# Relative attention: who copies the raw relative products out of PSUM

**Trace summary.** The page is one execution under the profiler, slowest core; times in us unless marked ns, Lnnn a source line. Parts: engine busy times, 40 slices in busy tenths (PEclk is TensorE's granted clock), DMA queues, the critical chain, the costliest instruction groups (busy, mean ns, idle before and its releaser), DMA issues. The chain is left out here.

```text
span 2630.7 us, 53024 instructions
## 1 busy us (share of the span) xinstructions
PE 1942.7 (74%) x16852; PEld 1574.8 (60%) x16852; DVE 1571.5 (60%) x6123; ACT 1328.3 (50%) x3128; POOL 1042.3 (40%) x1280
## 2 busy tenths in 40 slices
PE   6788888888885896888758888598996685776100
PEld 6455555555554795777647777488885684665100
DVE  2488888888886572111168997488887571111455
ACT  3688888888882322444348887344442103544000
POOL 1233333333330314555378885222221105555564
PEclk9799999999996798999979999799998557999555
DMA  6799989898982103454312221000000203554123
GB/s 210 258 315 296 305 296 297 299 296 299 299 298 83 59 1 98 139 142 142 108 42 51 60 60 44 18 1 1 1 1 21 76 1 121 157 156 139 47 64 81
DMA packets 198094, 353.97 MB, mean 135 GB/s; under 512 B 25280, under 2 KB 145856, under 8 KB 196800
## 3 DMA queue, kind: packets, MB, share of 16 engines
q1 hardware_dynamic: 140752, 294.77, 34.6%
q0 software_dynamic: 17664, 36.21, 5.6%
q10 hardware_dynamic: 39408, 19.60, 2.4%
HBM read 165.87 MB, written 145.52 MB: 118 GB/s over the span
## 5 line engine op out<-in xcount | busy, mean ns | idle before, releaser
L1357 POOL DMA_INDIRECT moe_route_rows_sb<-tokens,moe_taken x296 | 280.3, 947 | 343.3 <-PE moe_route_bank L1406 162.0
L668 POOL TENSOR_SCALAR_AFFINE_SELECT attend_raw_relative<-attend_raw_relative 128x508 f32<-128x508 f32 x256 | 161.5, 655 | 531.5 <-ACT attend_raw_relative L504 531.5
L1519 DVE COPY moe_route_y<-moe_route_bank 128x128 f32<-128x128 f32 x296 | 86.4, 292 | 460.8 <-issue 248.6
L1415 PE MATMUL moe_route_bank<-moe_route_rows_t,moe_route_w_now 128*128 128x128 f32 x1184 | 208.2, 300 | 138.2 <-issue 132.7
L424 PE MATMUL attend_turn_bank<-ident,attend_score 128*128 128x128 f32 x1536 | 241.6, 284 | 70.6 <-DVE attend_heads L589 50.0
L1415 PEld LDWEIGHTS moe_route_bank<-moe_route_rows_t,moe_route_w_now 128*128 128x128 f32 x1184 | 162.0, 197 | 197.1 <-issue 196.3
L504 ACT COPY attend_raw_relative<-attend_rel_bank 128x768 f32<-128x768 f32 x256 | 205.4, 803 | 113.8 <-PE attend_rel_bank L397 104.8
L424 PEld LDWEIGHTS attend_turn_bank<-ident,attend_score 128*128 128x128 f32 x1536 | 166.1, 141 | 151.4 <-DVE attend_heads L589 65.2
L510 ACT ACTIVATE attend_prob_t<-attend_turn_bank 128x384 f32<-128x384 f32 x512 | 229.6, 489 | 34.0 <-PE attend_turn_bank L424 33.8
L568 DVE CUSTOM_DVE_ANT_0 attend_score<-attend_score_bank,attend_relative 128x128 f32<-128x128 f32 x512 | 147.5, 288 | 127.0 <-PE attend_score_bank L397 67.3
L577 DVE TENSOR_SCALAR attend_score<-attend_score,attend_extreme 128x256 f32<-128x256 f32 x512 | 220.4, 431 | 0.0
(11 more groups left out here) (316 smaller groups left out, 5127.0 us busy)
## 6 DMA issues: line engine op xcount, KB each, us to landing
shear<-attend_raw_relative SPq DMA_DIRECT2D x128, 768.0 KB, 5.1
attend_relative<-shear SPq DMA_DIRECT2D x128, 768.0 KB, 6.8
moe_route_w_now<-moe_w SPq DMA_DIRECT2D x296, 129.0 KB
expert_out<-moe_route_y ACTq DMA_DIRECT2D x73, 256.0 KB
qk_heads<-project_qk SPq DMA_DIRECT2D x32, 256.0 KB, 2.6
heads_qk<-qk_heads SPq DMA_DIRECT2D x128, 64.0 KB
tokens<-moe_z SPq DMA_DIRECT2D x8, 1024.0 KB, 3.8
moe_route_rows_sb<-tokens,moe_taken POOLq DMA_INDIRECT x296
```

The costliest lines, as they stand in the source:

```text
L668: m = nc.gpsimd.affine_select(out=future, in_=future, compare_op=ALU.is_ge, fill=-BIG, base=1 - P, pattern=[[0, QUAD], [1, P - 1]], channe ...
L1357: nc.gpsimd.indirect_dma_start(rows_sb[:, s % TAKEN, :], None, c.tokens, bass.IndirectOffsetOnAxis(ex.taken[:, s // S, s % S:s % S + 1], 0 ...
L1415: mm = nc.tensor.matmul(hid_bank[u][:, k * P:(k + 1) * P], w1_now[r][:, k * P:(k + 1) * P], rows_t[u][:, :], start=True, stop=True)
```

**Starting point.**

| what | value |
| --- | --- |
| median of 3 runs | 2624.95 us |
| profiled execution: time, span | 2632.45 us, 2630.7 us |
| mean granted TensorE clock | 0.886 |
| 500 to 600 us: PE, DVE, ACT, POOL busy | 86.73, 82.50, 82.75, 32.96 us |
| 500 to 600 us: granted clock, DMA share | 1.00, 0.91 |
| copies of r_bank in 200 to 800 us (one per step) | 207 |

**Task.**

```python
srel = srel_skew(jnp.einsum('bhnd,hmd->bhnm', qx, ex))   # pad one column, reshape: row n shifts by n
qk = (jnp.einsum('bhnd,bhmd->bhnm', qx, kx) + srel) * inv_dim
mask = 1000000000.0 * jnp.triu(jnp.ones((n, n)), 1)
atten = jax.nn.softmax(qk - mask, axis=-1)
out = jnp.einsum('bhnm,bhmd->bhnd', atten, vx).transpose(0, 2, 1, 3).reshape(b, n, d)
return out @ Wp.T + bp
x = _layernorm(x + out)
```

**Change tried.** Of the copies of r_bank, those with an odd number (the second pair of a quad) are made by VectorE, at the head of its even steps, and count on a semaphore of their own; TensorE and GpSimd wait for both semaphores.

```diff
@@ -285,8 +285,8 @@
         consts_in, x_in = sem("consts_in"), sem("x_in")
         qk_in = [sem(f"qk_in{s}") for s in range(SLOTS)]
         sheared_out, sheared_in = ([sem(f"sheared_{n}{s}") for s in range(NQ)] for n in ("out", "in"))
-        rel_made, rel_moved, masked, qk_made, summed, first_centred, centred, turned, exped, pv_done = (
-            sem(n) for n in ("rel_made", "rel_moved", "masked", "qk_made", "summed", "first_centred", "centred", "turned", "exped", "pv_done"))
+        rel_made, rel_moved, rel_moved_odd, masked, qk_made, summed, first_centred, centred, turned, exped, pv_done = (
+            sem(n) for n in ("rel_made", "rel_moved", "rel_moved_odd", "masked", "qk_made", "summed", "first_centred", "centred", "turned", "exped", "pv_done"))
         extra_made, drained, v_ready, outs_ready, recip_done, biased, zeroed = (
             sem(n) for n in ("extra_made", "drained", "v_ready", "outs_ready", "recip_done", "biased", "zeroed"))
         stats_done, moments_done, eps_added, rstd_done, rows_done = (
@@ -376,7 +376,8 @@
                 work = []
                 if rel_of is not None:
                     no, slot, h = rel_of
-                    wait_past(pe, rel_moved, no)
+                    wait_past(pe, rel_moved, (no + 1) // 2)
+                    wait_past(pe, rel_moved_odd, no // 2)
                     for u in range(2):
                         g, quad = (h + u) % QUAD, h // QUAD
                         q, e = qk_st[32 * g:32 * (g + 1), slot, quad, 0:T], e_st[32 * g:32 * (g + 1), quad, :]
@@ -500,8 +501,10 @@
         @block.scalar
         def _(act):
             def move_relative(no, ring, half):
+                if half:
+                    return
                 act.wait_ge(rel_made, no + 1)
-                nc.scalar.copy(raw[:, ring, 2 * half:2 * half + 2, :], r_bank[:, :, 0:W]).then_inc(rel_moved, 1)
+                nc.scalar.copy(raw[:, ring, 0:2, :], r_bank[:, :, 0:W]).then_inc(rel_moved, 1)
 
             def exponents(t, h):
                 n = NH * t + h - LAG
@@ -559,6 +562,16 @@
                 s = nc.vector.memset(v_now[v][:, :, :, :], 0.0)
             s.then_inc(zeroed, 1)
 
+            def move_relative(no, ring):
+                dve.wait_ge(rel_made, no + 1)
+                nc.vector.tensor_copy(raw[:, ring, 2:4, :], r_bank[:, :, 0:W]).then_inc(rel_moved_odd, 1)
+
+            for k in range(1, AHEAD, 2):
+                q = k // 2
+                if q >= RAWS:
+                    dve.wait_ge(sheared_out[q - RAWS], 16)
+                move_relative(k, q % RAWS)
+
             def sum_scores(t, h, v):
                 n, quad = NH * t + h, h // QUAD
                 if h % 2 == 0:
@@ -628,6 +641,11 @@
                 settled = t >= 2
                 for s in range(STEPS):
                     h = 2 * s
+                    if not last and has_rel(t, s) and (s + AHEAD) % 2:
+                        ahead = (s + AHEAD) // 2
+                        free = ahead - RAWS
+                        dve.wait_ge(sheared_out[free % NQ], 16 * (t + free // NQ) + 16)
+                        move_relative(STEPS * t + s + AHEAD, (NQ * t + ahead) % RAWS)
                     if not last:
                         if s % 2 == 0:
                             dve.wait_ge(sheared_in[s // 2], 16 * t + 16)
@@ -662,7 +680,8 @@
 
             def mask(no, ring):
 
-                pool.wait_ge(rel_moved, 2 * no + 2)
+                pool.wait_ge(rel_moved, no + 1)
+                pool.wait_ge(rel_moved_odd, no + 1)
                 for b in range(BLK):
                     future = raw[:, ring, :, b * P + 1:(b + 1) * P]
                     m = nc.gpsimd.affine_select(out=future, in_=future, compare_op=ALU.is_ge, fill=-BIG, base=1 - P,
```

**Outcome.** The kernel now needs 2.6% more time.

The changed kernel takes 2694.18 us (median of 4 runs, 2689.05 to 2698.72) against 2624.93 us on the same chip: the ratio is 1.0264, 95% interval 1.0241 to 1.0287. The profiled execution has a span of 2697.0 us (2630.7 before) at a mean granted clock of 0.888 (0.886 before), and 1.00 in 200 to 800 us in both, so the clock is not in it. One of the four runs of the kernel before took 3140.1 us, a slow run, and does not enter the ratio.

The account below looks back on a forecast made before the run. The prediction took a loop of waits between engines, none full, to set the attention's pace. Losses of 0.75, twice 0.25 and 0.35 us made 1.6 us per batch, 50 us over 31 batches: 2672 us, range 2622 to 2715.

Parts of the forecast that it names:

- VectorE's load: VectorE's work per batch in the steady attention: predicted to rise from 19.1 to 22.7 us, still below 23.2.
- The direction and the mechanism: Attention's even steps: VectorE's copy delays sum, centring, exponential and late transposes; ScalarE can't use its free 0.8 us; slower, 2672 us.
- The copy's time: VectorE's copy of 768 columns: between ScalarE's 0.80 us and three times 0.405, taken as 0.9, an estimate.
- The step that failed: Loss per batch: 0.75 us with late transpose, 0.25 in two late-copy steps, 0.35 without late transpose; together 1.6.
- a little of the 50 us may be given back: Over the attention's 31 batches: part of the 50 us loss might be recovered; no size given.
- The 23.2: Steady attention: the predicted length in us of one batch of eight steps, against which VectorE's load was judged.
- The case on the other side: If exponentials end most waits, ScalarE's freed 0.8 us shortens the loop 0.5 us per batch; near 2609 us, no separate chance.
- the band given the highest chance: Whole kernel's time within 2% of before: chance 0.50, against 0.43 for slower and 0.07 for faster by over 2%.

**Why the prediction was right, and where it was not.**

The main cause of the measured outcome, 69 us slower (2624.93 to 2694.18 us): a batch of the attention is eight steps, and in every even step VectorE makes its copy of 0.957 us ahead of the sum that it owes in the same step, where ScalarE had made the copy beside that sum or behind it. The sum, ScalarE's centring, the exponentials behind that centring in ScalarE's list and TensorE's work on the bank that they free all come later. The number: with the same copies on VectorE behind the first sum of the step the kernel took 2632.18 us, 1.0023 times the kernel before. VectorE's load is not the cause: with the copies behind the sum it was busy 91.04 us of 500 to 600 us, with the copies ahead 89.03; and with GpSimd's mask left out, which gave VectorE about 1 us per batch, the change still cost 63.6 us over 31 batches, as it did with the mask (63.3), while 1.0 us of other work put on VectorE behind the sum of every even step cost 17.1 there.

Point by point:

- The direction and the mechanism were forecast: copy and sum in a row, and ScalarE unable to use what it was freed of. It held. ScalarE sat idle 141.7 us in 200 to 800 us ahead of its centring, against 5.6 before. With the exponentials put ahead of that centring, the two steps that lose most fell from 3.78 and 3.79 to 2.83 us, the length that they have in the kernel before with the same order. That was not the whole cost: in that order of ScalarE's list the change still took 2651.95 us against 2603.19, because TensorE now waited in steps 1, 5 and 7 for a normalisation that VectorE reached late. The prediction did not name this second path, and whether that lateness comes from the copy's place in VectorE's list or from how full the list is stays open. The Trainium skill, on the page "PSUM — Partial Sum Buffer", section "Engine vs sequencer instructions", says that the queues of ScalarE, VectorE and GpSimd are strictly first in, first out; the trace agrees, with an idle of 1.70 us in front of a centring (to 503.31) while the scores that the exponential behind it reads had been turned by 502.46.
- The copy's time was put at 0.9 us and was 0.957.
- The step that failed is a term of the sum. The loss was put at 0.75, 0.25, 0.25 and 0.35 us in steps 6, 4, 0 and 2, together 1.6 us per batch and 50 us. The batch lost 2.18 us (22.57 to 24.75): 0.78, 0.21, 0.77 and 0.24, and 0.19 in step 3, which was put at nothing without a reason: there ScalarE, held up in step 2, made its own copy late, and TensorE's next products waited 0.34 us for it. Step 0 carries most of the miss, 0.52 of 0.58 us. It was taken to be like step 4, where ScalarE's copy had started 0.53 us behind the sum, without a row of its own; but in step 0 copy and sum had started at 515.97 and 516.12, so all but 0.15 us of the copy was exposed. With VectorE's copies in steps 0 and 6 alone the kernel took 2673.65 us, against 2626.78 for the kernel before beside it: two steps, 47 us, where all four cost 69.
- That a little of the 50 us may be given back did not come: no step became shorter by more than 0.01 us, and 4.4 us more were lost ahead of the first batch's output.
- VectorE's load was put at 19.1 us before and 22.7 us after in a batch of 23.2. By its busy share in 500 to 600 us it was 18.6 in a batch of 22.57 before and 22.0 in one of 24.75 after. The 23.2 comes out of dividing 600 us by 207 copies, eight to a batch, although the copies end at 781 us, short of the window's end.
- The case on the other side, exponentials freed by ScalarE's relief and a time near 2609 us, did not come: VectorE's sum ended ScalarE's wait in all four even steps (96 waits in 200 to 800 us). ScalarE's relief does pay where the sum is not held up: with the copy behind the sum step 4 took 3.18 us instead of 3.58, which paid for what steps 1, 2 and 7 lost.
- 2694.18 us lies in the range of 2622 to 2715, a range wide enough for a sum that was 22 us short of it: 2672 us was named, and the band given the highest chance, within 2%, was missed with a ratio of 1.0264.

**What to carry to other kernels.**

When work moves to another engine, look first at what stood in parallel: a copy that ran beside a sum on another engine can cost most of its length if it is put ahead of that sum on the same one (0.77 us of 0.957 here, in the steps where others waited for the sum), whatever the busy shares say. Put it behind the result that others wait for; here that place alone was worth 62 us (2694.18 against 2632.18). Judge each step of a repeating pattern from its own rows, since steps that were taken to be alike lost 0.21 and 0.77 us, and check what else a later copy moves: here it shifted GpSimd's mask. The order of ScalarE's list was worth more than moving any copy: with all copies left on ScalarE and only its exponentials put ahead of the centring in even steps, the kernel took 2603.19 us, 0.9923 times the kernel before.

**What the runs showed of the hardware.**

VectorE's centring of 128x256 took 0.34 to 0.35 us alone. In the kernel before, one that started ahead of GpSimd's mask kept that time (at 510.87, the mask at 511.10), and the next one, which started while the mask ran, took 0.80 us (at 511.69); with the mask left out the mean over 200 to 800 us fell from 434 to 352 ns. The Trainium skill, on the page "SBUF — State Buffer", section "Who interferes with whom", says that VectorE's copy and tensor_scalar can enter a mode that takes a port pair shared with GpSimd, and that the later of the two is blocked until the first ends. The runs agree in that the two slow each other: with VectorE's copy put behind the sum the centring took 0.349 us in the mean and the mask's two instructions 1.37 us, where they had taken 1.24 in most steps of the kernel before. In the kernel before this meeting cost no time by itself (31 batches took 688.2 us without the mask, 688.9 with it). With 1.0 us of added work on VectorE (two batch-norm statistics that nobody waits for) behind the sum of every even step it was worth 46 us: that work cost the 31 batches 63.2 us with the mask and 17.1 without.
